# A transformer layer on eight cores: first stage reordered, a layer norm's output transposed by DMA, the first transform as 64x64 products

**Profile.** The page is one execution under the profiler, slowest core; times in us unless marked ns, Lnnn a source line. Parts: engine busy times, 40 slices in busy tenths (PEclk is TensorE's granted clock), DMA queues, the critical chain, the costliest instruction groups (busy, mean ns, idle before and its releaser), DMA issues.

```text
span 1993.5 us, 25088 instructions; the slowest of 8 cores (1990.0 to 1993.5 us)
## 1 busy us (share of the span) xinstructions
PE 1932.4 (97%) x9944; PEld 897.5 (45%) x9944; DVE 412.8 (21%) x589; ACT 353.3 (18%) x579; POOL 135.8 (7%) x248
## 2 busy tenths in 40 slices
PE   5679999999999999999999999999999999999999
PEld 5444444444444444444444444444444334444444
DVE  6993605000442000000000000000002331000000
ACT  5952031011112111111111111111112220000000
POOL 4000000000000000000000000000001010010100
PEclk9979999999999999999999999999999999999999
DMA  9930009442824877878777777777759366491940
GB/s 159 158 48 1 1 1 166 120 75 43 210 106 81 98 101 85 101 84 102 84 102 84 100 85 101 85 101 85 101 63 144 61 109 145 89 165 43 155 98 22
DMA packets 70511, 187.32 MB, mean 94 GB/s; under 512 B 7808, under 2 KB 25216, under 8 KB 67712
## 3 DMA queue, kind: packets, MB, share of 16 engines
q0 software_dynamic: 47424, 134.23, 43.4%
q1 hardware_dynamic: 18368, 43.10, 17.1%
q10 hardware_dynamic: 4608, 8.39, 1.3%
HBM read 286.36 MB, written 16.78 MB: 152 GB/s over the span
## 4 chain that ended last, share of the span: by engine, by line
PE 93%; DVE 5%; issue 1%; DMA 1%; ACT 0%; DVEq 0%; SPq 0%; ACTq 0%
PE pp L843 22%; PE pp L804 22%; PE pp L813 22%; PE pp L727 8%; PE pp L780 6%; PE pp L756 6%; DVE bn L466 4%; PE pp L717 3%; PE pp L793 1%; PE pp L826 1%; PE pp L660 1%; DVE mx L484 1%; DMA h64p_t<-h64p 1%; PE pp L637 1%; PE pp L767 0%
## 5 line engine op out<-in xcount | busy, mean ns | idle before, releaser
L804 PE MATMUL pp<-arena 128*128 128x512 bf16 x2048 | 462.9, 379 | 0.0
L813 PE MATMUL pp<-arena 128*128 128x512 bf16 x2048 | 462.9, 379 | 0.0
L843 PE MATMUL pp<-arena 128*128 128x512 bf16 x2048 | 447.4, 379 | 0.0
L813 PEld LDWEIGHTS pp<-arena 128*128 128x128 bf16 x2048 | 200.4, 98 | 241.6
L843 PEld LDWEIGHTS pp<-arena 128*128 128x128 bf16 x2048 | 197.8, 98 | 247.1 <-issue 12.9
L804 PEld LDWEIGHTS pp<-arena 128*128 128x128 bf16 x2048 | 200.3, 98 | 241.4
L566 DVE TENSOR_TENSOR arena<-arena,pp 128x512 bf16<-128x512 bf16 x128 | 88.1, 688 | 820.8 <-PE pp L813 820.8
L415 ACT ACTIVATE arena<-pp 128x512 bf16<-128x512 f32 x128 | 76.4, 597 | 763.9 <-PE pp L804 744.9
L727 PE MATMUL pp<-arena 128*128 128x512 bf16 x768 | 167.8, 379 | 0.0
L727 PEld LDWEIGHTS pp<-arena 128*128 128x128 bf16 x768 | 74.5, 98 | 91.6 <-issue 3.4
L780 PE MATMUL pp<-arena 128*128 128x512 bf16 x512 | 111.8, 379 | 0.0
(11 more groups left out here) (71 smaller groups left out, 808.9 us busy)
## 6 DMA issues: line engine op xcount, KB each, us to landing
arena<-w1H POOLq DMA_DIRECT2D x64, 512.0 KB, 6.1
arena<-w3H POOLq DMA_DIRECT2D x64, 512.0 KB, 5.2
arena<-w2H POOLq DMA_DIRECT2D x64, 512.0 KB, 7.3
arena<-xT POOLq DMA_DIRECT2D x32, 512.0 KB, 51.8
arena<-arena SPq DMA_DIRECT2D x120, 128.0 KB, 9.6
arena<-wvH POOLq DMA_DIRECT2D x16, 512.0 KB, 5.1
arena<-woH POOLq DMA_DIRECT2D x4, 2048.0 KB, 24.6
arena<-xT SPq DMA_DIRECT2D x8, 1024.0 KB, 5.9
```

Source lines behind the costliest of these rows:

```text
L804: mm = e.matmul(bank[u % 2], w1_sb[a % 4][:, c, :], y2[:, c, tt * 512:(tt + 1) * 512], start=(c == 0), stop=(c == 15))
L813: mm = e.matmul(bank[2 + u % 2], w3_sb[a % 4][:, c, :], y2[:, c, tt * 512:(tt + 1) * 512], start=(c == 0), stop=(c == 15))
L843: mm = e.matmul(bank[4 * (p % 2) + tc], hp[:, b, (4 * tg + tc) * 128:(4 * tg + tc + 1) * 128], w2_sb[q % 16][:, b % 4, :], start=(b == 0), ...
```

**Old kernel.**

| what | value |
|---|---|
| time, median of 3 | 1996.28 us (1995.73 to 2221.39) |
| profiled execution: its own time / its span | 1995.21 us / 1993.5 us |
| TensorE busy | 1932.4 us, 97% |
| VectorE, ScalarE, GpSimd busy | 412.8, 353.3, 135.8 us |
| chain that ended last, by engine | PE 93%, VectorE 5% |
| 16-product groups with W1, W3, W2 (L804, L813, L843) | 22% of the chain each |
| `had128` (L793) | 128 products, 48.5 us busy, 379 ns each |
| transposes of the second layer norm (L767) | 128, 8.5 us busy, 219 ns each |

**Task.**

```python
def layer(x):                                  # x: (2, 4096, 2048) f32
    y = layernorm(x)
    qf, kf = y @ Wq.T, y @ Wk.T                # rank 64, the same for all 16 heads
    p = softmax(qf @ kf.T)
    x = x + (p @ (y @ Wv.T)) @ Wo.T
    y = layernorm(x)
    hidden = silu(y @ W1.T) * (y @ W3.T)       # 8192 wide
    hidden = fwht(hidden)                      # Walsh-Hadamard over all 8192, / sqrt(8192)
    return x + hidden @ W2.T
```

**Change tried.** In the first stage TensorE no longer starts with the centring product: it follows the first tile's transposes, and VectorE does its part after two tiles' statistics. Transposes come last in a slot, the normalizations that ScalarE did go to VectorE, and the last group of keys and scores is handled in two halves. The second layer norm's output is transposed by DMA from SP's queue, one transfer for each 128 tokens. The first transform becomes eight 64x64 products for four units (two blocks, both token halves); ScalarE copies one half of the results and VectorE adds and subtracts the other. Units are taken in pairs of blocks for the two halves, and the last burst of the first transform moves behind `burst(3)`, into the down projection.

```diff
 
 TAIL = NA - 4
-UNITS = ([(0, 0), (1, 0), (0, 1), (1, 1)]
-         + [(a, tt) for a in range(2, TAIL) for tt in range(2)]
+UNITS = ([(a + da, tt) for a in range(0, TAIL, 2) for tt in range(2) for da in range(2)]
...
+        h1s = [carve(R3 + 6 * KB + 2 * KB * i, BF16, OWN) for i in range(2)]
         x3 = [carve(R3 + 2 * KB * i, F32, 512) for i in range(4)]
...
@@ -277,34 +263,38 @@
                 e.wait_ge(s_x2, 4 * ic + 4)
                 e.dma_start(out=x2_dram[ic * 128:(ic + 1) * 128, :],
                             in_=xb[ic % 3].rearrange("p b t -> p (b t)")).then_inc(s_xst[ic % 3], 16)
+                e.wait_ge(s_y2n, ic + 1)
+                if ic >= 1:
+                    e.wait_ge(s_y2t, 16 * ic)
+                e.dma_start_transpose(out=y2[:, :, ic * 128:(ic + 1) * 128],
+                                      in_=y2n[ic % 2].rearrange("p c t -> p (c t)")).then_inc(s_y2t, 16)
                 if ic + 3 < NI:
                     e.wait_ge(s_xst[ic % 3], 16 * (ic // 3 + 1))
-                    e.wait_ge(s_y2n, ic + 1)
...
-                                in_=h1s[a % 2][s * 64:(s + 1) * 64, :]).then_inc(s_sc[a % 2], 16)
+            e.wait_ge(s_y2t, 16 * NI)
+            for m in range(30):
+                e.wait_ge(s_h1e, 4 * m + 4)
+                for da in range(2):
+                    for s in range(2):
+                        row = s * 64 + 2 * m + da
+                        e.dma_start(out=hp[row:row + 1, :, :],
+                                    in_=h1s[s][da * 64:(da + 1) * 64, :]).then_inc(s_sc, 16)
             for tt in range(2):
-                for a in range(TAIL, NA):
-                    cols = slice(tt * 512, (tt + 1) * 512)
-                    e.wait_ge(s_h1e, UNIT_OF[a, tt] + 1)
-                    for s in range(2):
-                        e.dma_start(out=hp[s * 64 + a:s * 64 + a + 1, :, cols],
-                                    in_=h1s[a % 2][s * 64:(s + 1) * 64, cols]
-                                    ).then_inc(s_sct[2 * tt + a % 2], 16)
-            e.wait_ge(s_sc[0], 16 * TAIL)
-            e.wait_ge(s_sc[1], 16 * TAIL)
-            for k in range(4):
-                e.wait_ge(s_sct[k], 64)
-            e.wait_ge(s_h, 128)
+                e.wait_ge(s_h1e, 4 * (30 + tt) + 4)
+                for j in range(2):
+                    for da in range(2):
+                        row = TAIL + 2 * j + da
+                        e.dma_start(out=hp[row:row + 1, :, tt * 512:(tt + 1) * 512],
+                                    in_=h1s[0][da * 64:(da + 1) * 64, j * 512:(j + 1) * 512]
+                                    ).then_inc(s_sct[tt], 16)
...
-            def norm_act(jc):
-                e.wait_ge(s_nmr, jc // 4 + 1)
-                yv = y_tok[:, :, jc, :]
-                e.activation(yv, yv, AF.Identity, bias=nmr[:, jc:jc + 1],
-                             scale=rstd[:, jc:jc + 1]).then_inc(s_nmA, 1)
-
...
+            def kf_evict_pair(h):
+                e.wait_ge(s_kT, NG + h)
+                e.copy(kf[0:64, LAST + 256 * h:LAST + 256 * (h + 1)],
+                       bank_bf[5][0:64, 256 * h:256 * (h + 1)]).then_inc(s_kf, 1)
+
             e.wait_ge(s_cst, N_CST)
-            for slot in range(1, NJ + 2):
-                if slot <= NJ:
-                    t_evict(slot - 1)
-                if slot % 2 == 0 and slot <= NJ:
+            for slot in range(1, NJ):
+                t_evict(slot - 1)
+                if slot % 2 == 0:
                     rs((slot - 2) // 2)
-                if slot % 2 == 1 and 3 <= slot <= NJ + 1:
+                if slot % 2 == 1 and slot >= 3:
                     k_scale(slot - 3)
                     k_scale(slot - 2)
                 if slot % 4 == 3 and slot >= 7:
                     kf_evict((slot - 7) // 4)
-                if slot % 4 == 2 and 6 <= slot <= NJ:
-                    norm_act(slot - 3)
-            kf_evict(NG - 1)
+            t_evict(NJ - 1)
+            kf_evict_pair(0)
+            rs(NJ // 2 - 1)
+            k_scale(NJ - 2)
+            k_scale(NJ - 1)
+            kf_evict_pair(1)
 
...
             def silu(u):
                 e.wait_ge(s_g, u + 1)
-                if u >= 4:
-                    e.wait_ge(s_h, u - 3)
-                e.activation(sg[u % 4], bank[u % 2], AF.Silu).then_inc(s_silu, 1)
...
+                if u >= 6:
+                    e.wait_ge(s_h, 8 * ((u - 6) // 4 + 1))
+                e.activation(sg[u % 6], bank[u % 2], AF.Silu).then_inc(s_silu, 1)
+
+            def scatter_upper(tt):
+                e.wait_ge(s_h1e, 4 * (30 + tt) + 4)
+                for j in range(2):
+                    for da in range(2):
+                        row = 64 + TAIL + 2 * j + da
+                        e.dma_start(out=hp[row:row + 1, :, tt * 512:(tt + 1) * 512],
+                                    in_=h1s[1][da * 64:(da + 1) * 64, j * 512:(j + 1) * 512]
+                                    ).then_inc(s_sct[tt], 16)
+
+            def lo_copy(m):
+                e.wait_ge(s_h, 8 * m + 8)
+                if m >= 1:
+                    e.wait_ge(s_h1e, 4 * m)
+                for j in range(2):
+                    e.copy(lo_f[j], bank[4 + 2 * j]).then_inc(s_lo, 1)
 
             silu(0)
-            y2_evict(NI - 1)
             for u in range(1, 128):
                 silu(u)
-                h1_evict(u - 1)
+                if u % 4 == 0:
+                    lo_copy(u // 4 - 1)
+                if u == 126:
+                    scatter_upper(0)
...
-            h2_evict(0)
-            h1_evict(127)
-            for i in range(1, 32):
+            for i in range(4):
+                h2_evict(i)
+            lo_copy(31)
+            for i in range(4, 6):
+                h2_evict(i)
+            scatter_upper(1)
+            for i in range(6, 32):
...
-            e.wait_ge(s_wm, 1)
-            e.tensor_tensor(wqk, wqk_f, bank[7][:, 0:128].unsqueeze(1).broadcast_to([128, 16, 128]),
-                            ALU.subtract).then_inc(s_wc, 1)
+            def center():
+                e.wait_ge(s_wm, 1)
+                e.tensor_tensor(wqk, wqk_f, bank[7][:, 0:128].unsqueeze(1).broadcast_to([128, 16, 128]),
+                                ALU.subtract).then_inc(s_wc, 1)
...
-            def neg_mean(jc):
-                e.wait_ge(s_rs, 2 * (jc // 2) + 2)
-                e.scalar_tensor_tensor(nmr[:, jc:jc + 1], mv[:, jc, 0:1], -1.0,
-                                       rstd[:, jc:jc + 1], ALU.mult, ALU.mult).then_inc(s_nmr, 1)
-
...
+            def row_max_pair(h):
+                for k in range(2):
+                    e.wait_ge(s_S, NJ - 4 + 4 * h + 2 * k + 2)
+                    e.reduce_max(mx[:, 2 * k:2 * k + 2, NG - 1 + h:NG + h],
+                                 bank[2 * h + k].rearrange("p (i t) -> p i t", i=2, t=256),
+                                 axis=AX).then_inc(s_rm, 2)
+
             def max_row(hf, b):
-                e.wait_ge(s_rm, 32 * hf + 32)
-                e.reduce_max(m_col[:, 4 * hf:4 * hf + 4], mx[:, 4 * hf:4 * hf + 4, :],
+                e.wait_ge(s_rm, M1 + 32 * hf)
+                e.reduce_max(m_bf[:, 4 * hf:4 * hf + 4], mx[:, 4 * hf:4 * hf + 4, 0:NG + 1 - hf],
                              axis=AX).then_inc(s_mb, 1)
-                e.wait_ge(s_mb, 2 * hf + 1)
-                e.tensor_copy(m_bf[:, 4 * hf:4 * hf + 4], m_col[:, 4 * hf:4 * hf + 4]).then_inc(s_mb, 1)
                 e.wait_ge(s_tr, hf + 1)
...
 
             for slot in range(NJ):
                 stats(slot)
-                if slot % 4 == 1 and slot >= 5:
-                    neg_mean(slot - 2)
+                if slot == 1:
+                    center()
                 if slot >= 8:
                     row_max0(slot - 8)
-            dve_norms = [jc for jc in range(NJ) if not norm_on_act(jc)]
-            norm(dve_norms[0])
-            norm(dve_norms[1])
-            for n in range(NJ - 8, NJ):
-                row_max0(n)
+            row_max0(NJ - 8)
+            row_max0(NJ - 7)
+            norm(0)
+            row_max0(NJ - 6)
+            row_max0(NJ - 5)
+            norm(1)
+            row_max_pair(0)
+            row_max_pair(1)
             max_row(0, 4)
-            for jc in dve_norms[2:]:
+            for jc in range(2, NJ):
                 norm(jc)
...
+            def combine(m):
+                e.wait_ge(s_h, 8 * m + 8)
+                if 1 <= m <= 30:
+                    e.wait_ge(s_sc, 64 * m)
+                if m == 31:
+                    e.wait_ge(s_sct[0], 128)
+                for j in range(2):
+                    cols = slice(j * 512, (j + 1) * 512)
+                    bank_b = bank[4 + 2 * j + 1]
+                    e.wait_ge(s_lo, 2 * m + j + 1)
+                    e.tensor_tensor(h1s[0][:, cols], lo_f[j], bank_b, ALU.add).then_inc(s_h1e, 1)
+                    e.tensor_tensor(h1s[1][:, cols], lo_f[j], bank_b, ALU.subtract).then_inc(s_h1e, 1)
+
             for u in range(128):
                 e.wait_ge(s_silu, u + 1)
```

(205 more changed lines are left out.)

**Estimate beforehand.** TensorE, busy for 1932 of 1994 us, was taken to set the end. From 1996 us, 7 (first stage), 7 (layer norm) and 6.4 (first transform) came off and 2 of waits were added: 1978 us, range 1968 to 1990.

**Effect.** About level: a run takes 0.41% less time than it did.

The changed kernel took 1988.6 us (median of 7 executions) against 1995.73 us (median of 7), 7.1 us less; the ratio is 0.9959, with a 95% interval of 0.994 to 0.9978 (the quotient of the two medians is 0.9964). In some executions the cores of one die run at a lower granted clock and the time is longer; the ratios and the times of the experiments leave those out, and the rows of the experiment with earlier transfers come from a core of the die that was not touched.

A forecast was written before the change was run, and what follows sets the result against it.

The forecast's parts named there:

- the term for the end of the units: End of the units: the first transform's last burst, now later, may cost a wait of 1 us.
- The first stage: Before the attention's first product: statistics ending 5 us earlier and 2 us saved behind them, together 7 us.
- an earlier end of the statistics: First stage: VectorE catches up with the loads and ends its statistics about 117, 5 us earlier, no more.
- the shorter tail: First stage, from statistics to the product at 135.93: the halved last group and the dropped cast save 2 us.
- The claim that VectorE would keep up with the loads: First stage: with two statistics before the centring and no scaled means, VectorE catches up and ends about 117.
- The layer norm: Second layer norm: sixteen transposes of about 0.9 us, eight times, leave TensorE, saving 7 us; 1 us of wait added.
- the feared 20: Layer norm's transposing transfers: over 20 us each, one after another; eight at 22 us would give 2045 us in all.
- The first transform's products: First transform: eight 64x64 products at 0.66 us replace four at 0.86, saving 0.2 us 32 times, 6.4 us.

**Why the prediction was half right: the work came out of the stream as priced, and late transfers took over half of it back.**

The forecast was 1978 us, some 18 less than before, in a range of 1968 to 1990; the kernel came to 1988.6, 7.1 less. The range held it, but through a loss that the forecast did not contain.

**Main cause of the outcome.** The change takes about 19 us out of TensorE's path up to the last group of products with W3. Then 8.8 us are lost in one wait (7.9 to 8.9 on the eight cores): TensorE's second transform cannot start before transfers have brought it the first transform's results of units 120 to 123. The data of these transfers was complete at 1484.0, but ScalarE queued its four behind the silu of unit 126, at 1494.7 to 1497.9. The last of the four was thus queued only 7 us before the last W3 product ended at 1504.9, and it took 15.5 us. The idling then left TensorE at half its clock for 8 us: with TensorE kept busy on idle products during the wait, the clock stayed full, and the rest of the kernel took 470.7 us in place of 473.3 (medians over the cores; 470.5 and 473.4 on the slowest), so that cost 2.6 to 2.9 us more. Queuing the four transfers behind unit 124 in place of unit 126, with nothing else altered, took the wait to zero and the time to 1977.9 us. With the W2 loads held back in place of that, the last transfer took 8.6 us, the wait fell to about 1.9 us and the time to 1982.5 us: the loads stretch the transfers, and the late queuing leaves no room for that.

**The step that failed** is the term for the end of the units. The forecast allowed a wait of 1 us there, for the first transform's last burst, which was put off, and gave no row for it; it looked at the products and at the engines that copy and combine, and the transfers between the two transforms were not in the sum at all. At that point 8.8 us of wait and 2.6 to 2.9 of clock were measured. The burst that was put off cost about what was said: its own products 0.66 us, and a wait of 0.3 for VectorE's combination.

**The first stage: right in kind, 1.7 us too large.** The forecast was 5 us from an earlier end of the statistics and 2 from the shorter tail, 7 in all; the attention started 5.3 us earlier. The tail gave its 2 us: from the end of the last tile's statistics to the first attention product were 13.8 us and are now 11.9. But the statistics ended at 118.7, not at 117, so only 3.4 earlier. The claim that VectorE would keep up with the loads failed: it waited for tiles until 40.6 us, and from then on it needed 3.28 us for each tile, statistics and a row maximum, as before the change, and fell behind again. The scaled means that were taken out had cost it only about 0.1 us each, seven times.

**The layer norm: right.** The forecast was 7 us for eight groups of transposes, less 1 for a wait. The output projection shrank from 116.8 to 110.5 us, that is by seven groups of 0.89 us, and the eighth group, which stood behind the first unit, is gone too. The transposing transfers landed after a median of 4.7 us, where one was due every 14 us; the first took 17.8 us, near the feared 20, the next 7.4 and 6.4, and the other five 4.3 to 4.8, so none held the products up, and the 1 us of wait that was added did not come either. The Trainium skill, "Advanced Engine Details and Errata", section "DMA Advanced Topics", says that transposing transfers on this chip are as fast as plain ones. By medians to landing the trace does not show equal rates: 4.7 us for 512 KB within SBUF, against 4.8 us for the 1,024 KB of the plain store to HBM in the same stage. It was fast enough all the same.

**The first transform's products: right.** A burst of eight 64x64 products was priced at 0.66 us from the second transform's bursts, against 0.86 for four 128x128 products, and 0.66 is what the chain shows in the new place. The units shrank by 7.8 us in all, 0.9 of it the eighth group of transposes, so 6.9 where 6.4 were forecast; part of that is the burst that moved out.

**What a reader could have seen beforehand.** In the kernel before, the 64 KB scatter transfers at the end of the units took a median of 7.0 us, and the W2 loads began some 24 us before the units ended. The diff puts the four transfers behind the silu of the last unit but one, about 10 us before the units end, and queues them one after another, over some 3 us: at that median the last lands just as the units end, with no slack, and any slowing is a wait. How much slower they were, 15.5 us, could not be read from before. The W2 loads are not all of it: with most of them gone the four still took 7.5 to 9.1 us on the slowest core, while before the change eight queued in pairs among such loads took 6.8 to 8.1. Whether it is the four at a time, or their neighbouring target rows, was not tried. The Trainium skill, "DMA: Bandwidth & Descriptors", section "Rules for kernel authors", asks to issue a transfer early and wait for it late. The runs agree: issued about 10 us earlier, the same transfers took 13.9 us and cost no wait.

**What to carry to other kernels.**

When a change moves products, look for the transfer that stands between them and their user, and write down three times: when its data is complete, where in the issuing engine's list it is queued, and when its user comes; the slack must be compared with a landing time taken under the load of that moment, and with as many transfers queued together. A wait on TensorE is dearer than its length, since the products behind it can run at the lower clock. Moving these four issues by two units was worth 10.7 us here, more than either the layer norm's or the transform's saving.

**What the runs showed of the hardware.**

- A transfer of 64 KB from 64 partitions into one, the last of four queued together, took 15.5 us beside the W2 loads (DMA share 1.11 to 1.28 in those stretches) and 8.6 us without them (0.23). Queued in pairs in the kernel before, such transfers took 4.5 to 8.1 us, the upper end of that among W2 loads.
- A wait of TensorE of 8.8 us was followed by 8 us at a granted clock of 0.51, in which eight products of 512 columns took 3.52 us in place of 1.83; with TensorE busy on idle products during the wait, the clock stayed at 1.00 and 2.6 to 2.9 us were saved behind it. After the shorter waits that remained with the W2 loads held back (1.8 to 2.0 us) the clock fell on six of the eight cores, to 0.72 over 6 us on the slowest, and stayed at 1.00 on two, while in the run without the wait it stayed at 1.00. The Trainium skill, "TensorE: Matmul & The Clock Gate", Part 1, says that an idle array is throttled and that activity releases it; the long wait and the filled one agree, and after the short waits both outcomes occurred.
- Queuing a transposing transfer held SP's queue for 1.9 to 12.1 us, the first one longest, against 0.3 to 1.1 us for a plain one in the same stage.
- The DMA share is higher than before the change throughout the units (1.00 against 0.77 from 1000 to 1400, at 94 and 93 GB/s). It was not tried why, nor a variant with both the earlier queuing and the W2 loads held back.
